# Cross-attention of a decoder layer: head pairs stacked through DRAM in place of block-spread queries

## What was changed

The heads lie in two parts of eight. Rounded halves of queries and keys (batch b+1, during position b) are written to DRAM and read back as stacks: per pair of heads 96 rows, (high, low, high) of the keys over (high, high, low) of the queries, with zeros in the queries where a row is of the other head. The sum over 96 rows is the three passes, so the shifted scores are one pass of 200 columns per pair of heads, and the row scores one product of 100 queries per head. Stacks have three buffers, with their semaphores by batch modulo 3 and those of keys by half. The query scale goes into the weights, the bias of the values is folded into the projection's, values leave PSUM on ScalarE, and the context's low half is made on GpSimd, which no longer spreads queries. Keys and queries have a PSUM bank of their own and no longer share the scores'. The tokens x1 and the residual are loaded from ScalarE's queue. The loop has six positions in place of two. Of the old code the diff shows only what its main lines replace.

```diff
-PARTS = [(0, 5), (5, 5), (10, 6)]
-PR = 96
-MASK_ROW, MAX_ROW = 96, 97
+PARTS = [(0, 8), (8, 8)]
+PR = 128
+PAIRS = N2 // 2
+STACK = 6 * D2
+MASK_ROW, MAX_ROW, ROWS = STACK, STACK + 1, STACK + 3
...
+        k_parts, q_parts = sb("b_k_parts", [PR, 2, 2, SC], F32R), sb("b_q_parts", [PR, 2, 2, S], F32R)
+        k_stack, q_stack = sb("b_k_stack", [ROWS, 3, PAIRS, SC], F32R), sb("b_q_stack", [ROWS, 3, PAIRS, 2, S], F32R)
+        v = sb("b_v", [CTX[0][1], 2, 3, N2, D2 + 1])
...
+        probs = sb("b_probs", [CTX[0][1], 3, 2, 4 * S])
...
+            for b in range(-1, 6):
+                position(known(b))
+            with eng.Fori(1, B // 6) as i:
+                for q in range(6):
...
+            def load_mask(x):
+
+                if live(x):
+                    wait(sp, shifted_ready, 12 * (x.n - 2))
+                    sp.dma_start(raw(k_stack[MASK_ROW:MASK_ROW + 1, x.s, :, :]),
+                                 io["mask_f"][bass.ds(x.n, 1), :].unsqueeze(1).to_broadcast([1, PAIRS, SC])).then_inc(mask_in[x.s], 16)
+
+            def queries_out(x):
+                if live(x):
+                    sp.wait_ge(q_evac, x.n + 1)
+                    sp.dma_start(io["queries"][x.p].rearrange("a t r s -> r (a t) s"),
+                                 raw(q_parts[:, :, :, :]).rearrange("r a t s -> r (a t) s")).then_inc(q_out, 16)
+
+            def stack_queries(x):
+                if live(x):
+                    sp.wait_ge(q_out, 16 * x.n + 16)
+                    for copy, part in enumerate((0, 0, 1)):
+                        heads = io["queries"][x.p, part].rearrange("t (j h d) s -> h d (t j) s", j=PAIRS // 2, h=2)
+                        for h in range(2):
+                            r = 2 * D2 * copy + D2 * h
+                            sp.dma_start(raw(q_stack[r:r + D2, x.s, :, h, :]), heads[h]).then_inc(q_in[x.s], 16)
+
+            def keys_out(x, t):
+                if live(x):
+                    sp.wait_ge(k_evac, 2 * x.n + t + 1)
+                    sp.dma_start(io["keys"][x.p, :, t].rearrange("a r s -> r a s"), raw(k_parts[:, :, t, :])).then_inc(k_out[t], 16)
+
+            def stack_keys(x, t):
+                if live(x):
+                    sp.wait_ge(k_out[t], 16 * x.n + 16)
+                    for copy, part in enumerate((0, 1, 0)):
+                        r, j = 2 * D2 * copy, PAIRS // 2
+                        sp.dma_start(raw(k_stack[r:r + 2 * D2, x.s, j * t:j * t + j, :]),
+                                     io["keys"][x.p, part, t].rearrange("(j r) s -> r j s", j=j)).then_inc(k_in[t][x.s], 16)
+
+            def stack_maxima(x):
+                if live(x):
+                    for row, m, made in ((MAX_ROW, max_hi, max_hi_made), (MAX_ROW + 1, max_lo, maxT_evac)):
+                        sp.wait_ge(made, x.n + 1)
+                        sp.dma_start(raw(q_stack[row:row + 1, x.s, :, :, :]).rearrange("o a h s -> o (a h) s"),
+                                     raw(m[:, :])).then_inc(max_in[x.s], 16)
...
+            def position(at):
+                now = at(0)
+                load_context(at(2))
+                load_mask(at(1))
...
+                queries_out(at(1))
+                keys_out(at(1), 0)
+                stack_queries(at(1))
+                keys_out(at(1), 1)
+                stack_keys(at(1), 0)
+                stack_keys(at(1), 1)
+                stack_maxima(now)
...
+            def context_lo(x):
+                if live(x):
+                    pool.wait_ge(c_hi_made, x.n + 1)
+                    wait(pool, v_ready, 3 * (x.n - 1))
+                    pool.tensor_tensor(c_lo[:, x.p], c_T[:, :, :], raw(c_hi[:, x.p]), ALU.subtract).then_inc(c_split, 1)
...
+            def queries(x):
+                if first(x):
+                    pe.wait_ge(wq_made, 2)
+                pe.wait_ge(x1T_evac, x.n + 1)
+                for t in range(2):
                     for k in range(KE):
+                        last = pe.matmul(front_ps[:, S * t:S * t + S], wq[:, k, PR * t:PR * t + PR], x1_T[:, k, :],
+                                         start=(k == 0), stop=(k == KE - 1))
                 last.then_inc(q_ready, 1)
 
+            def keys(x, t):
                 if t == 0:
+                    if first(x):
+                        pe.wait_ge(w_split, 1)
+                    pe.wait_ge(c_split, x.n + 1)
+                    pe.wait_ge(q_evac, x.n + 1)
+                else:
+                    pe.wait_ge(k_evac, 2 * x.n + 1)
+                for i, (w, c) in enumerate(passes(wk_hi, wk_lo, c_hi, c_lo)):
+                    for k in range(KE):
+                        last = pe.matmul(front_ps[:, 0:SC], w[:, k, PR * t:PR * t + PR], c[:, x.p, k, :],
+                                         start=(i == k == 0), stop=(i == 2 and k == KE - 1))
+                last.then_inc(k_ready, 1)
...
+                wait(pe, max_done, 16 * (x.n - 1) + 14 + turn)
...
+            def rows(x, t):
+                if t == 0:
+                    pe.wait_ge(q_in[x.s], 96 * x.third + 96)
+                    pe.wait_ge(mask_in[x.s], 16 * x.third + 16)
+                if t % 8 == 0:
+                    pe.wait_ge(k_in[t // 8][x.s], 48 * x.third + 48)
                 if t < 3:
+                    pe.wait_ge(v_evac, 3 * x.n + VALUES.index(t) + 1)
                 else:
+                    pe.wait_ge(max_done, 16 * x.n + t - 2)
+                pe.matmul(stream_ps[t % 3][0:S, 0:SC], q_stack[0:MASK_ROW + 1, x.s, t // 2, t % 2, :],
+                          k_stack[0:MASK_ROW + 1, x.s, t // 2, :], start=True, stop=True).then_inc(score_ready, 1)
...
-                for i, (k, q) in enumerate(passes(k_hi, k_lo, q_hi, q_lo)):
-                    last = pe.matmul(exp_ps[e % 2][0:n, 0:w], k[0:MAX_ROW + 1, p, part, c0:c0 + n],
-                                     q[0:MAX_ROW + 1, p, col:col + w], start=(i == 0), stop=(i == 2))
+                if e == 0:
+                    pe.wait_ge(max_in[x.s], 32 * x.third + 32)
+                wait(pe, exp_done, 12 * x.n + e - 1)
+                for i in range(2):
+                    last = pe.matmul(exp_ps[e % 2][0:n, 2 * S * i:2 * S * i + 2 * S], k_stack[:, x.s, 2 * r + i, c0:c0 + n],
+                                     q_stack[:, x.s, 2 * r + i, :, :].rearrange("r h s -> r (h s)"), start=True, stop=True)
                 last.then_inc(shifted_ready, 1)
...
-                        last = pe.matmul(o_ps[32 * q:32 * q + 32, S * quad:S * quad + S], v[0:n, p, j, h, :],
-                                         probs[0:n, j, S * h:S * h + S], start=(j == 0), stop=(j == 2),
+                        last = pe.matmul(o_ps[32 * q:32 * q + D2 + 1, S * quad:S * quad + S], v[0:n, x.p, j, 4 * quad + q, :],
+                                         probs[0:n, j, quad % 2, S * q:S * q + S], start=(j == 0), stop=(j == 2),
...
+            def position(at):
+                now, coming, then, old, far = at(0), at(1), at(-1), at(-2), at(2)
+                if live(coming):
+                    queries(coming)
+                for e in range(12):
+                    if live(then):
+                        shifted(then, e)
+                    if live(now):
+                        for t in range(4 * e // 3, 4 * (e + 1) // 3):
+                            rows(now, t)
+                    if e in (1, 3) and live(coming):
+                        keys(coming, e // 3)
+                    if e in (4, 7, 10) and live(then):
+                        attend(then, (e - 4) // 3)
+                    if e == 5 and live(old):
+                        project(old)
+                    if e == 9 and live(old):
+                        turn(old)
+                    if e == 11 and live(old):
+                        route(old)
+                if live(then):
+                    attend(then, 3)
+                if live(far):
+                    turn_x1(far)
+                if live(coming):
+                    values(coming, 0)
+                if live(old):
+                    slots(old)
+                if live(now):
+                    maxima(now)
+                if live(coming):
+                    values(coming, 1)
+                    values(coming, 2)
+                if live(then):
+                    sums(then)
...
+                last = pe.matmul(misc_ps[0:D2 + 1, 0:E], v_bias[:, quad, :], wp[:, quad, :], start=(quad == 0), stop=(quad == 3))
+            last.then_inc(fold_ready, 1)
...
+            def load_x1(x):
+                if live(x):
+                    wait(act, x1T_ready, x.n - 1)
+                    act.dma_start(x1_nat[:, x.p, :], io["x1"][bass.ds(x.n * S, S), :]).then_inc(x1_in[x.p], 16)
+
+            def load_residual(x):
+                if live(x):
+                    wait(act, added, x.n - 1)
+                    act.dma_start(x1_res[:, x.p, :], io["x1"][bass.ds(x.n * S, S), :]).then_inc(res_in[x.p], 16)
...
+            def exp(x, e):
+                r, j = e // 3, e % 3
+                n = CTX[j][1]
```

(205 more changed lines are left out.)

479 lines of the change are left out of this document (185 added, 294 removed).

## The computation

```python
q = (x @ q_w + q_b).reshape(b, n, h, d)            # b 32, n 100, h 16, d 16
kv = (context @ kv_w + kv_b).reshape(b, s, 2, h, d)  # s 361
k, v = kv[:, :, 0], kv[:, :, 1]
attn = jnp.einsum('bnhd,bshd->bhns', q, k) * d ** -0.5
attn = jnp.where(context_mask[:, None, None, :], -jnp.inf, attn)
attn = jax.nn.softmax(attn, axis=-1)
out = jnp.einsum('bhns,bshd->bnhd', attn, v).reshape(b, n, c)
return out @ proj_w + proj_b
```

## The kernel as it stood

| | |
|---|---|
| median of 3 | 1531.93 us (1531.2 to 1533.65) |
| the profiled execution | 1530.35 us, span 1528.5 us |
| busy share of the span | TensorE 92%, VectorE 68%, ScalarE 47%, GpSimd 36% |
| DMA | 80.13 MB, 52 GB/s |
| granted TensorE clock | 0.97 over the span |

### One profiled run, no edit

How to read it: one execution, slowest core, us unless ns; L and a number is a source line. 1 busy time by engine, 2 the same in 40 slices (tenths; PEclk the granted TensorE clock), 3 DMA queues, 4 the chain that set the end, 5 groups by cost and what they waited for, 6 DMA issues and landing times. The chain is left out here.

```text
span 1528.5 us, 33838 instructions
## 1 busy us (share of the span) xinstructions
PE 1405.4 (92%) x10594; PEld 1198.0 (78%) x10595; DVE 1047.0 (68%) x2485; ACT 710.9 (47%) x2193; POOL 543.2 (36%) x483
## 2 busy tenths in 40 slices
PE   6999999999947999999999999999999629999997
PEld 5899989999846888888888888888888417777775
DVE  6888988899845777777777777777777313434433
ACT  7888778878713344344344344344444202222221
POOL 2454454545536234334334334324324121212122
PEclk9999999999987999999999999999999759999999
DMA  3212221222123121101111101111110061001000
GB/s 145 50 43 58 66 60 37 64 62 65 33 65 97 52 66 56 52 21 55 53 40 55 53 21 55 53 42 53 53 30 17 9 214 42 30 28 31 31 28 13
DMA packets 74859, 80.13 MB, mean 52 GB/s; under 512 B 43625, under 2 KB 64585, under 8 KB 74282
## 3 DMA queue, kind: packets, MB, share of 16 engines
q1 hardware_dynamic: 69530, 64.71, 15.3%
q0 software_dynamic: 3968, 7.63, 1.7%
q10 hardware_dynamic: 1296, 7.01, 1.3%
HBM read 66.84 MB, written 12.99 MB: 52 GB/s over the span
## 5 line engine op out<-in xcount | busy, mean ns | idle before, releaser
L829 ACT ACTIVATE down<-b_bank 120x300 f32<-120x300 f32 (+3 forms) x384 | 193.7, 504 | 274.2 <-PE b_bank L726 269.9
L970 DVE TENSOR_REDUCE b_neg_max<-b_bank 125x1 f32<-125x361 f32 (+1 forms) x416 | 212.9, 530 | 103.3 <-PE b_bank L708 103.0
L644 POOL TENSOR_TENSOR b_q_hi<-b_qT_hi,b_block_of 96x500 fp32r<-96x500 f32 (+1 forms) x96 | 109.2, 1161 | 443.9 <-DVE b_qT_hi L912 443.9
L331 POOL TENSOR_TENSOR a_diag<-a_probs,a_ident 100x800 f32<-100x800 f32 x64 | 124.9, 1951 | 219.6 <-ACT a_probs L286 215.4
L286 ACT ACTIVATE a_probs<-a_scores,a_neg_max 100x100 f32<-100x100 f32 x512 | 185.6, 366 | 3.9 <-DVE a_share L378 2.1
L1186 PE MATMUL c_bank<-gate_up,c_x_T 128*128 x512 | 158.5, 463 | 0.6 <-ACT c_x_T L1236 0.6
L708 PE MATMUL b_bank<-b_k_hi,b_q_hi 97*125 97x362 f32 (+1 forms) x416 | 142.7, 346 | 2.9 <-DVE b_neg_max L970 1.9
L726 PE MATMUL b_bank<-b_q_hi,b_k_hi 98*120 98x300 f32 (+3 forms) x384 | 142.7, 372 | 0.3
L1186 PEld LDWEIGHTS c_bank<-gate_up,c_x_T 128*128 128x128 f32 x512 | 95.7, 192 | 49.2 <-issue 2.5
L726 PE MATMUL b_bank<-b_q_hi,b_k_lo 98*120 98x300 f32 (+3 forms) x384 | 132.8, 346 | 0.0
L726 PE MATMUL b_bank<-b_q_lo,b_k_hi 98*120 98x300 f32 (+3 forms) x384 | 132.4, 345 | 0.0
(11 more groups left out here) (185 smaller groups left out, 3397.7 us busy)
## 6 DMA issues: line engine op xcount, KB each, us to landing
a_shareT<-shares SPq DMA_DIRECT2D x128, 100.0 KB, 2.9
down<-in_ctxT SPq DMA_DIRECT2D x32, 362.0 KB, 3.0
gate_up<-in_gate_up SPq DMA_DIRECT2D x15, 704.0 KB, 5.5
gate_up<-x SPq DMA_DIRECT2D x64, 100.0 KB
down<-in_down ACTq DMA_DIRECT2D x8, 768.0 KB, 9.2
c_x_tile<-sorted SPq DMA_DIRECT2D x32, 128.5 KB, 2.1
a_x_raw<-in_xT SPq DMA_DIRECT2D x9, 400.0 KB, 4.1
a_x_nat<-in_x SPq DMA_DIRECT2D x8, 400.0 KB
```

The source lines that it names most:

```text
L331: pool.tensor_tensor(diag[:, c % 2].rearrange("s i b t -> s (i b) t"), probs[:, c % 2].rearrange("s i b t -> s (i b) t"), eye, ALU.mult).t ...
L644: pool.tensor_tensor(cols, raw(q[:, part, :]).unsqueeze(1).to_broadcast([PR, n, S]), block_of[:, h0:h0 + n].unsqueeze(2).to_broadcast([PR, ...
L829: act.activation(probs[0:n, j, col:col + w], exp_ps[e % 2][0:n, 0:w], ACT.Exp).then_inc(exp_done, 1)
L970: dve.tensor_reduce(neg_max[0:w, t:t + 1], stream_ps[t % 3][0:w, 0:S2], AX_X, ALU.max, negate=True).then_inc(max_done, 1)
```

## Timing with the edit

The kernel now needs 10.0% more time.

| | before | after |
|---|---|---|
| median of 4 | 1531.57 us (1530.01 to 1533.65) | 1683.31 us (1681.43 to 1692.06) |
| ratio | | 1.1001, 95% interval 1.096 to 1.1042 |
| profiled execution, span | 1530.35, 1528.5 us | 1682.76, 1680.8 us |
| granted TensorE clock | 0.97 | 0.873 |
| DMA | 80.13 MB | 156.93 MB |

The account below looks back on a forecast made before the run. TensorE sets the pace until VectorE's chain comes next: 17.5 us plus 1.0 of wait makes 18.5 per batch against 22.7, times 32 is 134 us less, some 5 back: about 1402 us, range 1340 to 1490.

Parts of the forecast that it names:

- The step that failed: VectorE per batch: giving up the context's low half saves 0.90 us, part of the fall from 17.3 to about 15.3 us.
- The price of a wait: Per batch, VectorE no longer hidden behind TensorE: 1.0 us added, mainly for the maxima's row to reach the shifted scores.
- The engines' own sums: Per batch: TensorE minus 5.1 us, leaving about 17.5; VectorE from about 17.3 to about 15.3 us.
- The time of 0.1 us per 200-column product: Shifted scores on TensorE: 24 products at 0.1 us, 2.4 us in place of 6.6, minus 4.2 per batch.
- The way to the other side that it named: Shifted scores at plain f32 pace, 0.34 us per product: 8.2 us, batch 24.7, about 1600 us; slower in all 0.24.
- The wait of VectorE's chain: Reciprocal (2.65 us) before the next batch's reductions, and the maxima's row crossing before the shifted scores: 1.0 us per batch.
- 5 were allowed: Once per run: the folding and the first staging through DRAM cost some 5 us back.
- The staging through DRAM: Stacks written to DRAM and read back: only the first staging was priced, with the folding some 5 us.

## Looking back

### Why the prediction was wrong

The prediction forecast 1402 us, 130 less than before; measured were 1683.31, 152 more, 281 above the forecast. The main cause of the outcome was in none of its terms: **GpSimd's subtraction for the context's low half, moved there by the change, runs into VectorE's normalization. That takes 2.6 us in place of 0.4, TensorE stands still for it, and then runs about 10 us at half clock.** With that subtraction merely made to wait for the normalization, the kernel took 1536.52 us: 147 of the 281 us are this one collision. Even without it the change gains nothing; the other 134 us are a wait that was sized too small and two terms that were left out or nearly so.

- **The step that failed** counted the move of the context's low half from VectorE to GpSimd as 0.90 us that VectorE gives up, and put what it does on GpSimd at nothing, without a reason. It priced the engines one by one. The kernel before had the same sign in its timeline: seven of its 32 normalizations took 0.89 to 1.32 us, where the shortest took 0.40, and these too ended 0.15 or 0.16 us behind one of GpSimd's elementwise operations. TensorE waited at most 0.4 us anywhere between 700 and 1100 us there. One of the seven, held to the end of the second of three GpSimd operations of about 1 us each (the first row merges the three):

```profile
809.51 3.19 POOL L644 TENSOR_TENSOR b_q_lo<-b_qT_lo,b_block_of 96x500 fp32r<-96x500 f32 x3
...
810.34 1.32 DVE L928 TENSOR_SCALAR b_y<-b_y,b_mv,b_rstd 100x256 f32<-100x256 f32 x1
```

- **The price of a wait** was put down as its length. In the changed kernel TensorE waited 70.6 us for 32 normalizations, with the later subtraction 16.0. Of the 147 us, 60 are idle time of TensorE in all and 88 are busy time, for the same 9962 products: the clock was 0.79 over the steady part and 0.91 to 0.94 without the collision. That it is for the larger part this idle stretch that costs the clock, and not the DMA or the new products, is shown by filling it: eleven more products in the stretch, collision left as it was, took the kernel from 1683 to 1606 us.
- **The engines' own sums** were right: 17.5 us per batch forecast for TensorE, and at full clock a position has 17.8 us of busy time against 22.4 before (196.45 of 200 us, times 22.8); 15.3 forecast for VectorE, and 15.1 measured. The time of 0.1 us per 200-column product was met.
- **The way to the other side that it named**, that rounded-f32 products under 256 columns might run at the pace of plain f32 ones (0.34 us each), does not occur: 0.10 us each. The slower outcome, to which it gave a chance of 0.24, came by another road and went beyond the 1600 us named for it.
- **The wait of VectorE's chain** was seen, but mis-sized and put in the wrong place: 1.0 us per position was added, mainly for the maxima's row on its way to the shifted scores. For that row TensorE waited 0.8 us in 400 us once the collision was gone. It waited 2.3 us per position for the low half of the queries, behind a 2.66 us reciprocal, and 0.4 us each at two other places. With the reciprocal cut to 8 columns (and the collision gone) the kernel took 1460.56 us, 76 less than the 1536.52 us. With reciprocal and division moved behind the low half of the queries instead it took 1569.08 us: the wait went over to the row scores, and the clock fell.
- **The rest of the way**, from 1402 to 1536 us, adds up so. Positions without collision and away from the back edges average 21.5 us, not 18.5: 3.0 x 31 = 93 us, most of it the wait above (19.2 us with the reciprocal cut). The pipeline starts one stage deeper, with waits of 9.9 and 4.7 us: the first reciprocal starts at 531.24 us in place of 503.60 (529.67 with the collision gone), 26 us where 5 were allowed. At the three back edges of the six-position loop, where it jumps to its start, a position is about 5 us longer, 16 in all; in the kernel before, with two positions in the loop, none is. The sum, 93 + 21 + 16 = 130, is near the 134 us measured.
- **The staging through DRAM** nearly doubled the bytes (80.13 to 156.93 MB) but is not what costs in the steady part: TensorE waited 0.8 us in 400 for a DMA once the collision was gone, with a DMA share of 0.58.

The Trainium skill, "Advanced Engine Details and Errata", section on VectorE's performance modes, says that VectorE's second SBUF port is shared with GpSimd, so that operations of VectorE in a two-port mode and GpSimd's block each other. By that page an operation of the normalization's kind with source and target in SBUF, both with an even row length as here (256), can use such a mode. The trace agrees as far as it goes: 0.41 us alone, 2.61 us with GpSimd's 1.72 us operation, at whose end it was held, while eight reductions that read PSUM during such a subtraction kept their 0.52 to 0.53 us. That it is the port, and not something else the two share, no run here separates.

On the clock the Trainium skill, "TensorE: Matmul & The Clock Gate", Part 1, has two states, half rate when idle and full rate when busy. The rows agree: stretches within one state have 0.50 or 1.00, that is 1.2 or 2.4 GHz. The fall to 0.50 came about 1 us after the engine had become busy again, behind an idle stretch of 2.5 us.

What is not settled: what the normalization is held by before the subtraction's recorded start; why the idle 2.3 us ahead of the keys cost the clock in some positions and not in others (of two neighbouring ones without the collision, both with that wait, one had 1.00 and 20.96 us, the next 0.92 and 22.04); and why the back edges grew when filler products were put in. No run took the loop apart.

### What to carry to other kernels

Before an elementwise operation is moved to an idle GpSimd, look in VectorE's timeline at what will run beside it, and order the two when TensorE waits for the VectorE operation: one such wait was worth 147 us here. Look for operations on the same data shape whose duration varies (0.40 to 1.32 us in the kernel before) and compare their ends with GpSimd's. When TensorE goes from 98% busy to waiting a few microseconds per stage, price each wait by the clock behind it too (here 60 us of idle time came with 88 us of longer busy time). A few filler products in the idle stretch tell the clock's part from the wait's, 77 us of 147 here; removing the wait gave the whole. A position that is shorter by 20% on the fullest engine has to be checked against the next chain, here VectorE's with its reciprocal, from the end of one position into the next.

### What the runs showed of the hardware

- Rounded-f32 products of 200 columns start 0.10 us apart at full clock, those of 300 columns 0.14 and of 500 columns 0.225; there is no step upwards between 300 and 200.
- A normalization of 100 x 256 f32 on VectorE takes 0.41 us alone and 2.6 us beside a GpSimd subtraction of 128 x 724, more than that subtraction's own 1.72 us; it ends 0.15 or 0.16 us behind it in all 25 cases.
- 2.5 us of idle TensorE were followed, about 1 us after work had begun again, by 9.7 us at half clock under full load. Adding 11 products in the idle stretch made the kernel 77 us faster.
- In the kernel whose loop has six positions, the position at a back edge is about 5 us longer (once VectorE stands 3.21 us with nothing to wait for that the profile shows); in the kernel before, with two, the distances show nothing. No run changed the loop's length alone.
